# The context of the softmax cores made by GpSimd, one group sooner

### What is the reference?

```python
def attention(x, wq, wk, wv, wo, bo):          # 16 heads of 8, causal
    q, k, v = [(x @ w).reshape(b, t, 16, 8) for w in (wq, wk, wv)]
    attn = softmax(where(mask, -inf, q . k) / sqrt(8))
    return (attn . v).reshape(b, t, 128) @ wo + bo
def ffn(x):
    x = x + attention(layernorm(x), ...)
    return x + moe_ff(layernorm(x), ...)       # top 2 of 8 experts, hidden 256, silu gate
x = x + 0.5 * ffn(_layernorm(x))
x = x + linear_attention(_layernorm(x))        # elu + 1 features, causal
x = x + 0.5 * ffn(_layernorm(x))
```

### What was edited?

In the softmax cores the context of all batches but the last moves from VectorE in group 2 to GpSimd in group 1, behind the reciprocal root of batch b-2 and, from the fifth batch on, one scatter, and ahead of the slots of batch b-3. GpSimd has no reciprocal here: it raises the denominator to the power -1, which it reads from a new constant `less`. The last batch's context stays with VectorE. The numbers of the VectorE chain links follow, and the six load semaphores of the experts are shared by both mixtures. The copy of the first half of pv_sb now waits for the context of the batch before in the softmax cores too.

```diff
+        less = sb("less", [P, T, H])
@@ phases
-        phases = [dict(shared, n=n, soft=soft, w=0 if soft else 1, back_links=4 if soft else 4,
+        phases = [dict(shared, n=n, soft=soft, w=0 if soft else 1, back_links=2 if soft else 4,
@@ ScalarE, pv_read
-                if not ph["soft"] and hf == 0 and not (isinstance(b, int) and b == 0):
+                if hf == 0 and not (isinstance(b, int) and b == 0):
                     sc.wait_ge(ph["cx_in"], ph["n"] * B + b)
@@ VectorE, back_add
-                c.n = 2
+                c.n = 2 if last else 0
@@ VectorE, iteration
-                    if g == 2 and place > 0:
+                    if not ph["soft"] and g == 2 and place > 0:
                         back_context(ph, b - 1)
@@ GpSimd, first_constants
+                c.link(nc.gpsimd.memset(less[:, :, :], -1.0))
@@ GpSimd
+            def back_context(ph, b):
+
+                c = Chain(gp, ph["cp_num"], b)
+                gp.wait_ge(ph["pv_out"], ph["n"] * (2 * B) + 2 * b + 2)
+                if b:
+                    gp.wait_ge(ph["filled"], fill_no(ph, b - 1, "b1") + 1)
+                nc.gpsimd.tensor_tensor(num[:, :, :, :], pv_sb[:, :, :, 0:HD], pv_sb[:, :, :, HD + 1:VC], ALU.add)
+                c.link(nc.gpsimd.tensor_tensor(rden[:, :, :], pv_sb[:, :, :, HD], less[:, :, :], ALU.pow))
+                nc.gpsimd.tensor_tensor(cx[:, :, :].rearrange("p t (h d) -> p t h d", h=H), num[:, :, :, :],
+                                        rden[:, :, :].unsqueeze(3).to_broadcast([P, T, H, HD]), ALU.mult)\
+                    .then_inc(ph["cx_in"], 1)
@@ GpSimd, iteration
                     if ph["soft"] and g == 0 and place > 1:
                         back_rstd(ph, b - 2)
+                    if ph["soft"] and g == 1 and place > 0:
+                        back_context(ph, b - 1)
                     if ph["soft"] and g == 1 and place > 2:
                         slots(ph, b - 3)
```

More of the change, by code:

```diff
@@ L231, in build @@
         of_soft = both + "y_in scored negm_in stats2 rstd2 n2_in cp_back x_in "
-        of_soft += "cv_route cv_place n2_kept top_in chosen_in ranked cp_slot scattered"
+        of_soft += "cv_route cv_place n2_kept top_in chosen_in ranked cp_slot scattered cp_num"
         of_linear = both + "neg_in exp_in full_in k_turn_done k_nat_in state_done state_in carry_done carry_in"
-        phases = [dict(shared, n=n, soft=soft, w=0 if soft else 1, back_links=4 if soft else 4,
+        phases = [dict(shared, n=n, soft=soft, w=0 if soft else 1, back_links=2 if soft else 4,
                        **sems(n, of_soft if soft else of_linear)) for n, soft in enumerate((True, False, True))]
         e_in, last_ctx = sem("e_in"), sem("last_ctx")
+        x_loaded = [sem(f"x_loaded_{i}") for i in range(XB)]
         mixtures = [dict(**sems(f"m{n}", "x_turn x_hi_in h2f_in x_lo_in up_done silu_in hid_in hid_hi_in hid_lo_in down_done "
                                 "y_in dest_in tabled added add_chain chain"), n=n, e_in=e_in,
-                         x_loaded=[sem(f"x_loaded_m{n}_{i}") for i in range(XB)],
+                         x_loaded=x_loaded, x_base=[n * len(range(i, NTI, XB)) for i in range(XB)],
                          y_kept=[sem(f"y_kept_m{n}_{i}") for i in range(YG)],
@@ L585, in turn @@
                 def turn(t):
-                    pe.wait_ge(m["x_loaded"][t % XB], 16 * (t // XB + 1))
+                    pe.wait_ge(m["x_loaded"][t % XB], 16 * (m["x_base"][t % XB] + t // XB + 1))
                     if t >= 2:
@@ L1112, in back_add @@
                 if not ph["soft"]:
-                    c.n = ph["back_links"] - 2
+                    c.n = 2
                     nc.vector.tensor_tensor(x_all[:, b, :, :], src, x_all[:, b, :, :], ALU.add)\
@@ L1141, in back_add @@
                 nc.vector.bn_aggr(mv2[:, 1, :], st2[:, 1, :]).then_inc(ph["stats2"], 1)
-                c.end(ph["back_links"])
+                c.end(4 if last else 2)
             def x_step(ph, b):
```

### What did one profiled run look like?

The page is one execution under the profiler, slowest core; times in us unless marked ns, Lnnn a source line. Parts: engine busy times, 40 slices in busy tenths (PEclk is TensorE's granted clock), DMA queues, the critical chain, the costliest instruction groups (busy, mean ns, idle before and its releaser), DMA issues.

```text
span 1311.5 us, 33571 instructions
## 1 busy us (share of the span) xinstructions
PE 999.4 (76%) x11497; PEld 747.4 (57%) x11644; DVE 1079.9 (82%) x2403; ACT 771.3 (59%) x1170; POOL 541.8 (41%) x767
## 2 busy tenths in 40 slices
PE   2789888888746998366788868898888888469980
PEld 2667666666634666245455546676666666346660
DVE  5789999999977887687588878799999999668876
ACT  1369877777734555133465544588777777445550
POOL 3402455546573666210023330014655555636660
PEclk8899999999958999577798878899999999689995
DMA  3573333233302332233221205211110110022326
GB/s 102 173 242 119 97 115 110 71 104 123 97 27 74 89 90 66 84 121 115 71 71 54 61 18 175 70 34 47 48 45 31 49 46 16 30 72 88 91 66 200
DMA packets 146338, 111.56 MB, mean 85 GB/s; under 512 B 15664, under 2 KB 140848, under 8 KB 146224
## 3 DMA queue, kind: packets, MB, share of 16 engines
q1 hardware_dynamic: 124080, 78.70, 20.6%
q0 software_dynamic: 9088, 18.76, 4.0%
q10 hardware_dynamic: 13056, 12.59, 2.8%
HBM read 43.49 MB, written 59.82 MB: 79 GB/s over the span
## 4 chain that ended last, share of the span: by engine, by line
DVE 39%; issue 21%; PE 15%; ACT 10%; POOL 8%; DMA 3%; DVEq 1%; ACTq 1%; SPq 1%; POOLq 0%
DVE negm L1067 8%; POOL ys L1492 4%; DVE negm L1071 3%; DVE p_lo L1330 3%; PE banks L445 3%; ACT pf L884 2%; DVE pf L1337 2%; DVE x_all L1025 2%; DVE p_lo L1079 2%; ACT p_hi L746 2%; PE banks L480 2%; ACT yb L773 1%; DVE p_lo L1083 1%; DVE st L1138 1%; DMA pf<-ys 1%
## 5 line engine op out<-in xcount | busy, mean ns | idle before, releaser
L729 ACT ACTIVATE pf<-banks 128x1536 f32<-128x1536 f32 x128 | 185.8, 1451 | 109.8 <-PE banks L467 108.3
L1079 DVE TENSOR_TENSOR p_lo<-pf,p_hi 128x1536 f16<-128x1536 f32 x128 | 223.8, 1748 | 1.4 <-ACT p_hi L746 1.2
L1492 POOL DMA_INDIRECT ys<-y_out,dest x156 | 149.8, 960 | 117.0 <-ACT y_out L890 92.0
L746 ACT CAST p_hi<-pf 128x1536 f16<-128x1536 f32 x128 | 188.6, 1474 | 2.0
L1443 POOL DMA_INDIRECT xs<-n_all,slot x128 | 164.8, 1288 | 55.0 <-issue 37.8
L1469 POOL TENSOR_SCALAR rs<-mv 128x2 f32<-128x2 f32 x32 | 46.2, 1445 | 325.2 <-DVE mv L1141 269.3
L1067 DVE TENSOR_REDUCE negm<-banks 128x4 f16<-128x1024 f32 x128 | 155.9, 1218 | 17.8 <-PE banks L445 8.7
L467 PEld LDWEIGHTS banks<-ident,negm 128*128 128x128 f16 x1536 | 119.5, 98 | 79.4 <-issue 4.1
L445 PE MATMUL banks<-kst,qst 96*128 96x128 f16 x1536 | 129.8, 221 | 35.8 <-DVE negm L1067 25.5
L460 PE MATMUL banks<-qst,kst 96*128 96x512 f16 x384 | 148.5, 387 | 2.8 <-ACT pf L729 2.8
L467 PE MATMUL banks<-ident,negm 128*128 128x128 f16 x1536 | 149.8, 220 | 0.4 <-issue 0.4
(11 more groups left out here) (208 smaller groups left out, 2460.0 us busy)
## 6 DMA issues: line engine op xcount, KB each, us to landing
xs<-zeros SPq DMA_DIRECT2D x128, 130.0 KB
qk_d<-p_hi ACTq DMA_DIRECT2D x48, 256.0 KB, 2.3
x_nats<-xs SPq DMA_DIRECT2D x78, 130.0 KB
qst<-qk_d SPq DMA_DIRECT2D x192, 48.0 KB
kst<-qk_d SPq DMA_DIRECT2D x48, 192.0 KB
pf<-ys SPq DMA_DIRECT2D x32, 256.0 KB, 3.1
v_hl<-v_all SPq DMA_DIRECT2D x48, 136.0 KB
qk_d<-p_lo SPq DMA_DIRECT2D x96, 64.0 KB, 1.8
```

Source lines behind the costliest of these rows:

```text
L729: nc.scalar.activation(pf[:, g % 2, :, :, :].rearrange(flat), banks_t[:, :, :].rearrange("p a b -> p (a b)"), ACT.Exp, scale=HD ** -0.5).t ...
L746: nc.scalar.copy(p_hi[:, g % 2, :, :, :].rearrange(flat), pf[:, g % 2, :, :, :].rearrange(flat))\
L1079: nc.vector.tensor_tensor(lo, pf[:, g % 2, :, :, :].rearrange(flat), hi, ALU.subtract)\
L1492: nc.gpsimd.indirect_dma_start(ys, bass.IndirectOffsetOnAxis(ap=dest[:, t % YB, h:h + 1], axis=0), y_out[:, t % YB, h, :], None).then_inc( ...
```

### How long did it take before?

| what | value |
|---|---|
| median of 3 runs | 1309.8 us (1308.25 to 1311.05) |
| span of the profiled execution | 1311.5 us |
| busy: PE, DVE, ACT, POOL | 76%, 82%, 59%, 41% of the span |
| first softmax core, window 90 to 385: PE, DVE, ACT, POOL busy | 243, 272, 227, 150 of 295 us |
| granted TensorE clock in that window | 0.96 |
| second softmax core, window 790 to 1140: DVE, POOL busy | 315, 147 of 350 us |
| one batch in the steady loop (VectorE, 239.58 to 258.61) | 19.03 us |
| exponential L729, high part L746, low part L1079, each | 1451, 1474, 1748 ns |
| maxima L1067 and L1071, each | 1218, 678 ns |
| pv_sb full (copy L753 by ScalarE, 241.59, 0.37 us) | 241.96 |

### What was expected?

VectorE sets the softmax cores' pace at 19.03 us a batch; the late context makes it 21.5 us, so some 25 batches at 2.5 us each add 62 us. Predicted 1372 us, range 1335 to 1412.

### Did it help?

The kernel now needs 8.7% more time.

The changed kernel takes 1423.88 us (median of 4 runs, 1420.52 to 1426.98), the kernel before 1309.03 us in the same comparison: a ratio of 1.0874, with an interval of 1.0839 to 1.0909. It is 115 us slower. The forecast was 1372 us with a range up to 1412: the right side, and a little over half of the loss (62 of 115 us).

A forecast was written before the change was run, and what follows sets the result against it.

The forecast's parts named there:

- the chain behind the context: From ready context to next maxima: turn and scores 2.7 us, values 0.6, output product 1.2, next scores' first part 0.6.
- What VectorE is spared: Steady softmax batches: three VectorE instructions go, about 1.2 us a batch, 36 us over 30 batches if nothing else moved.
- The cost of the power: On GpSimd: 719 ns for 2 elements, 3248 for 18, 158 ns each further one, so about 5.5 us for 32 denominators.
- The sum on GpSimd: Context's sum over 256 elements on GpSimd, behind the statistics and a scatter: 0.7 us, plus 1.2 us for following a scatter.
- dear first operation: On GpSimd, the first operation after a scatter is some 1.2 us longer, read from a first tensor_scalar of 1.56 us.
- The loop: Late context delays the maxima, which lead to the aggregates that release GpSimd again: 21.5 us a batch instead of 19.03.
- How many batches: Some 25 batches of the two softmax cores run with the full delay, 2.5 us each: 62 us more.
- The other side: Power costs little per element (0.7 us), context ready before 246.32, kernel about 1276 us; chance of faster 0.09.

### Why the forecast had the right side and too small a loss

**Main cause.** Raising 32 denominators to -1 takes GpSimd 5.47 us, where VectorE's reciprocal took 0.35. The context is ready 12.8 us after VectorE's aggregates in place of 9.0; TensorE and ScalarE meet it in order ahead of scores and high parts, so each batch waits; and in the wait TensorE's granted clock falls to 0.50. With the power replaced by a product, and all else left on GpSimd, the kernel took 1284.2 us, against 1423.9 with the power and 1310.4 for the kernel before beside it. With the power, and TensorE kept at work in the wait so that its clock stayed at 1.00, it took 1377.0. Of the power's 140 us, 93 are thus the lateness, and 47 the clock.

**The step that failed: the chain behind the context, priced at full clock.** The forecast took 5.2 us from the context to the next batch's maxima: 2.7 for the turn and the scores, 0.6 for the values, 1.2 for the output product, 0.6 for the next scores, all at the matmul lengths of the kernel before, and so 21.5 us a batch. That TensorE would run slower after waiting was put at nothing. In the batch shown the chain took 7.3 us (256.85 to 264.16): 4.0, 0.7, 1.7 and 0.9. TensorE had been idle for 3.58 us, and then ran at a granted clock of 0.50, with 0.43 us from one matmul of 512 columns to the next. This is what the Trainium skill ("TensorE: Matmul & The Clock Gate", Part 1) describes: the array runs at 1.2 GHz when it has been idle and at 2.4 GHz once busy, 426.7 against about 215.7 ns for 512 columns. The trace agrees: 0.43 us behind the wait, and 0.22 where the wait is filled.

With 14 matmuls in the wait, whose results nobody reads, the clock stayed at 1.00 and the chain took 4.6 us. One sum then gives each of these batches (all in us, the context counted from the end of the aggregates):

| kernel | to the context | context to next maxima | maxima to next aggregates | batch |
|---|---|---|---|---|
| forecast for the change | 13.1 | 5.2 | 3.2 | 21.5 |
| the change, the batch shown | 12.8 | 7.3 | 3.2 | 23.3 |
| the change, the two that follow in turn | 12.8 | 6.2, 6.8 | 3.2 | 22.2, 22.7 |
| the change with TensorE kept at work | 12.8 | 4.6 | 3.2 | 20.6 |
| the power on 16 of the 32 denominators | 10.4 | 4.6 | 3.2 | 18.2 |

At a full clock the forecast's own chain was thus 0.6 us too long, and the clock added 1.6 to 2.7 us, 2.1 in the mean. That the forecast of 1372 us lies near the 1377.0 of the kernel whose clock doesn't fall is in part luck: its batch was 0.9 us too long, and this made up for some 14 us that five odd batches of that kernel took beyond the ordinary and that the forecast did not hold.

**What VectorE is spared: right for a batch, too high for the kernel.** The forecast said 1.2 us a batch, worth 36 us if nothing else moved. Without the power a batch fell from 19.03 to 17.81 us. Over each core that is 16 to 17 us (from the first aggregates to the last 255.1 and 256.0 us, before 271.7 and 272.0); the whole kernel gained 26 us. In the profiled executions the stretches outside the cores took some 5 us more; why stays open.

**The cost of the power: right.** From 719 ns for 2 elements and 3248 ns for 18 the forecast drew a line to 5.5 us for 32; measured 5.47, and 2.94 for 16. The Trainium skill ("GPSIMD Engine Reference", section 3.1) puts a two-input addition on GpSimd at about twice VectorE's time. The trace is milder: the same product of 256 elements took 0.63 us on GpSimd and 0.42 on VectorE. It is the power, not the elementwise work, that is out of scale here.

**The sum on GpSimd: nearly right in size, for a wrong reason.** The forecast put power, sum, product and a dear first operation behind a scatter together at 8.4 us. From the start of the sum to the end of the product it is 7.6 us (249.27 to 256.85), and the sum took 1.43 us, not the 1.9 supposed. The dear first operation is a misreading. The 1.56 us of the first tensor_scalar, from which it was taken, and the 1.43 us of the sum are set by VectorE's low part, which was running when they began: in the changed kernel it ends at 250.18, and the sum at 250.70. With no low part running, the same operations are short, behind a scatter too:

```profile
114.30 0.67 POOL L1474 TENSOR_TENSOR num<-pv_sb 128x256 f32<-128x256 f32 x1 [2.48 <-ACT pv_sb L755]
```
```profile
1059.02 0.27 POOL L1428 TENSOR_TENSOR at_slot<-onehot,pos 128x32 f32<-128x32 f32 x1
```

The first is the sum in the changed kernel. The second, in the kernel before, starts 0.04 us behind a scatter, at a moment when no low part runs; in an ordinary batch it starts inside one (241.97) and takes 1.55 us.

**The loop: right in kind, with one link wrong.** The forecast had the maxima behind the late context release GpSimd through the aggregates. In the chain of waits the link is the exponentials of group 1 and, behind them on ScalarE, the scaling of the normalized rows and the copy of pv_sb, for which GpSimd waits 0.56 us; they start from the same delayed scores. That the delay goes through the order of work, a kernel shows whose turn and copy of the context stand behind the scores and exponentials of group 3: it took 1355.2 us, with the same work on GpSimd.

**How many batches: about right.** The forecast let 25 batches grow by 2.5 us, 62 us in all. From the first aggregates to the fourteenth, 13 steps in each core, all 26 steps grew, by 3.8 us in the mean, and the next step of each core by 2.2 and 2.6 us; each core grew by 51.4 us. What was missing was in the size of the step, not in the count.

**The other side.** It was to happen if the power had little cost per element; it has 158 ns each. With a product in its place the kernel came out at 1284, near the 1276 named for it.

### What carries over to other kernels?

When work leaves a busy engine for an idle one, price its slowest operation at the size it will have, from the same operation at two other sizes in the trace, and follow the result to every engine that takes it in order. If TensorE is the one that waits, add what its clock costs afterwards: here a wait of 3.6 us was followed by matmuls at half speed, which cost 2.1 us a batch in the mean on top of the 2.8 us that the lateness itself cost (20.6 us a batch at full clock against 17.8 without the power). A power half as long on the same path cost only the 23 us that the change could have won (1307 us against 1284), so find out how much slack the path has before loading it.

### What did the runs show of the hardware that was not expected?

- The clock makes the loss jump, and a short wait can be enough. With the power on 16 denominators TensorE waited about 1.2 us for the context in nearly every batch, and the granted clock stayed at 1.00 (18.24 us a batch). In two batches of that kernel, with waits of 0.96 and 1.21 us, it fell to 0.50 all the same (19.9 us). In the kernel with the turn behind the scores a wait of 1.84 us, and soon after it a short one for the copy of cxt, was followed by a stretch at 0.60 (20.43 us a batch), and in the changed kernel a wait of 3.58 us by one at 0.50 (22 to 23 us). Why one short wait is followed by the low clock and the next one like it is not, stays open.
- VectorE's cast of 128x4 values to topf took 0.16 us before and 0.60 us after (median 603 ns), though it doesn't touch the context. The timeline shows why:

```profile
256.27 0.60 DVE L1166 CAST topf<-topi 128x4 f32<-128x4 uint32 x1
```

  It starts 0.05 us after GpSimd's product of the context (256.22, 0.63 us) and ends with it. In the kernel without the power, where the product ran at another moment, the cast's median is 162 ns again. The Trainium skill ("SBUF — State Buffer", the section "SBUF: two separate sides") says that VectorE and GpSimd share a pair of ports, which a GpSimd instruction and a VectorE instruction in a two-port mode, or with two inputs in SBUF, can't use together: the one that starts first has it for the whole instruction. The trace agrees for the cast. It does not for the power: a low part, two inputs in SBUF, starts at 251.83 inside the power (250.67 to 256.14) and takes its usual 1.75 us. The cast's 0.44 us cost nothing here, since VectorE was to wait anyway.
- The other way round the wait is longer. A GpSimd operation that starts while VectorE's low part runs ends only behind it: in 26 of the 30 batches with a context on GpSimd in the changed kernel the sum starts inside a low part and takes 0.78 to 1.43 us, and each time it ends 0.52 to 0.55 us after it, while it takes 0.67 or 0.68 us in the other four. The first tensor_scalar takes 1.55 us against 0.24 in the same way, ending 0.1 us after the low part. About 0.75 us of the 12.8 us to the context are this.
